# A two-layer graph network on one core: the gather of segment maxima joins the message stage, quarter-end rows are spread by TensorE, and the node columns go from 100 to 98

### What does this kernel compute?

```python
h = relu(layernorm(x))                                     # (12500, 64)
m = relu([h[dst], h[src] - h[dst]] @ W1 + b1) @ W2 + b2    # layer 0, one row per edge
x = x + where(isfinite(segment_max(m, dst)), ..., 0)
h = relu(layernorm(x))
e = [h[src], edge_attr] @ W1a + b1a                        # layer 1, one row per edge
e = relu(batchnorm(e)) @ W2a + b2a
s = segment_sum(e, dst)
x = x + relu(batchnorm([h, s] @ W1b + b1b)) @ W2b + b2b
```

### What was edited?

1. **Blocks 2 and 3 become one block.** The barrier between them goes. POOL's list runs from the last sender gather straight into the gathers of the maxima, now 14 steps (`NSTEP3`) of 7 columns (`NB3`) into four buffers (`MS`). SP counts stored steps of the edge pass in `blocks_out` (`confirm`, lag 5). Ahead of each gather step POOL loads a number, `blocks_needed`, and waits for that many. Block 1 works the number out: where the last edge of the step's columns and that of the step before lie in the same quarter, it is the edge's step in that quarter plus 1, otherwise 104. With 17 edges to a node, a step of 7 columns covers 15,232 edges, so the first three steps ask for about 30, 60 and 90 and the fourth, which crosses a quarter's end, for 104. The index copy is gone.
2. **PE spreads the quarter-end rows.** Block 1 keeps 0/1 factors (`mid_of`, four to a column) and gates. At the start of the block PE turns `mid_of` (14 transposes of 28 rows) and ACT copies it out. After the last store SP loads the three quarter-end rows onto 28 partitions. DVE makes `mid_rhs` from them in four operations, and one matmul of 28x128 by 28x448 per step gives the value of every node in PSUM. The five operations of lines 873 and 877 are gone.
3. **DVE's node operations have one input in PSUM.** `with_mid` now lies in the PSUM tensor `send_t`, the spread rows in `ps_msg`.
4. **98 columns.** `NI` 100 becomes 98, `NB` in block 1 10 becomes 14, `NS` 5 becomes 7 (14 steps, before 20), `NC` in block 6 5 becomes 7 (14 steps, before 20).
5. **In place.** The maxima are stored into `recv_edges`. `entries` moves into a part of `node_sums`.

```diff
-    NI = 100
+    NI = 98
-    NB = 10
+    NB = 14
-    NS = 5
+    NB3 = 7
+    NSTEP3 = NI // NB3
+    NS = 7
-    max_edges = dram("max_edges", (EP, C))
+    max_edges = recv_edges
...
+                ends = column_end[:, NB3 - 1::NB3]
+                once.inc(nc.vector.memset(quarter_of[:, 0:1], 0.0))
+                once.link(nc.vector.tensor_scalar(quarter_of[:, 1:], ends, EQ - 0.5, None, ALU.is_gt))
...
+                once.link(nc.vector.tensor_scalar(blocks_needed[:, :], block_f[:, :], float(QB), None, ALU.add))
...
-                pipeline(sp, QB, U, [(3, store), (0, load)])
-                for s in range(U):
-                    sp.wait_ge(stored[s], 64 * (QB // U))
+                def confirm(r, s):
+                    sp.wait_ge(stored[s], 64 * (r + 1))
+                    sp.sem_inc(blocks_out, 1)
+
+                pipeline(sp, QB, U, [(3, store), (0, load), (5, confirm)])
+                for b in range(3):
+                    last = (b + 1) * EQ - 1
+                    sp.dma_start(mid_max[:, b, :], max_edges[last:last + 1, :].rearrange("a c -> (a c)").partition_broadcast(KMID)).then_inc(mid_in, 16)
...
+                def gather_max(r, s):
+                    k = r * MS + s
+                    needed = pool.value_load(blocks_needed[0:1, k:k + 1], min_val=1, max_val=QB)
+                    pool.wait_ge(blocks_out, needed)
+                    pool.sem_inc(pool_passed, 1)
+                    at_least(pool, max_used, k - MS + 1)
+                    for i in range(NB3):
+                        col = k * NB3 + i
+                        pool.indirect_dma_start(out=max_in[:, s, i, :], out_offset=None, in_=max_edges,
+                                                in_offset=bass.IndirectOffsetOnAxis(ap=end_row[:, col:col + 1], axis=0)).then_inc(max_got[s], 16)
...
+                def spread_mid(r, s):
+                    k = r * 4 + s
+                    at_least(pe, max_used, k - 3)
+                    nc.tensor.matmul(of_mids[s], mid_of_t[:, k * P:(k + 1) * P], mid_rhs[:, :, :].rearrange("p i c -> p (i c)"),
+                                     start=True, stop=True).then_inc(mid_spread, 1)
...
-                    for b in range(3):
-                        part = with_mid[:, :, :] if b == 0 else at_mid[:, b - 1, :, :]
-                        join_chain.inc(nc.vector.tensor_tensor(part, mid_max[:, b, :].unsqueeze(1).broadcast_to([P, NB, C]),
-                                                               spans_mid[:, b, cols].unsqueeze(2).broadcast_to([P, NB, C]), ALU.add))
...
+                    at_least(dve, mid_spread, k + 1)
+                    at_least(dve, max_got[s], 16 * NB3 * (r + 1))
+                    nc.vector.tensor_tensor(with_mid, max_in[:, s, :, :], of_mids[s].rearrange("p (i c) -> p i c", c=C), ALU.max).then_inc(max_used, 1)
                     at_least(dve, max_used, k + 1)
+                    join_chain.link(nc.vector.tensor_tensor(with_mid, with_mid, b2_all[:, :].unsqueeze(1).broadcast_to([P, NB3, C]), ALU.add))
+                    join_chain.link(nc.vector.tensor_tensor(with_mid, with_mid, has_edge[:, cols].unsqueeze(2).broadcast_to([P, NB3, C]), ALU.mult))
+                    join_chain.link(nc.vector.tensor_tensor(nodes[:, cols, :], nodes[:, cols, :], with_mid, ALU.add))
...
-            NC = 5
+            NC = 7
```

More of the change, by code:

```diff
@@ L136, in gnn_kernel @@
     OUT_OF_RANGE = 1.0e6
-    assert 3 * P < NBLK <= 4 * P and N < PAD_DST and NGRP <= 1024
+    assert 3 * P < NBLK <= 4 * P and N < PAD_DST and NGRP <= 1024 and SSTEP == 2 * NSTEP and NB // 2 <= 8
     def dram(name, shape, dt=F32):
@@ new lines, in _, with by_step @@
+                    once.link(nc.vector.scalar_tensor_tensor(out=spans[:, b, :], in0=node_f[:, :], scalar=mids_f[:, b, 1:2],
+                                                             in1=spans[:, b, :], op0=ALU.is_equal, op1=ALU.mult))
+                def by_step(row):
+                    return row.rearrange("p (k i) -> p k i", i=NB3)
+                once.link(nc.vector.tensor_tensor(both[:, :, :], spans[:, 0:2, :], spans[:, 1:3, :], ALU.mult))
+                for b in range(2):
+                    once.inc(nc.vector.tensor_tensor(mid_of[:, :, b, :], by_step(spans[:, b, :]), by_step(both[:, b, :]), ALU.subtract))
@@ new lines, in _ @@
+                once.link(nc.vector.tensor_copy(mid_of[:, :, 2, :], by_step(spans[:, 2, :])))
+                once.link(nc.vector.tensor_tensor(both[:, 0, :], spans[:, 0, :], spans[:, 1, :], ALU.max))
+                once.link(nc.vector.tensor_tensor(both[:, 0, :], both[:, 0, :], spans[:, 2, :], ALU.max))
+                once.link(nc.vector.tensor_scalar(mid_of[:, :, 3, :], by_step(both[:, 0, :]), -1.0, 1.0, ALU.mult, ALU.add))
+                for b in range(4):
+                    once.inc(nc.vector.tensor_scalar(above[:, b:b + 1], part_f[:, :], b * NB3 - 0.5, None, ALU.is_gt))
@@ new lines, in _ @@
+                once.wait()
+                once.link(nc.vector.tensor_tensor(of_mid[:, :], above[:, 0:3], above[:, 1:4], ALU.subtract))
+                for b in range(2):
+                    once.inc(nc.vector.tensor_tensor(chained[:, b:b + 1], mids_f[:, b, 0:1], mids_f[:, b + 1, 1:2], ALU.is_equal))
+                once.wait()
+                once.link(nc.vector.tensor_tensor(chained[:, 2:3], chained[:, 0:1], chained[:, 1:2], ALU.mult))
+                once.inc(nc.vector.scalar_tensor_tensor(out=gates[:, 0:1], in0=of_mid[:, 1:2], scalar=chained[:, 0:1], in1=of_mid[:, 0:1],
+                                                        op0=ALU.mult, op1=ALU.add))
```

222 lines of the change are left out of this document (128 added, 94 removed).

### What did one profiled run look like?

How to read it: one execution, slowest core, us unless ns; L and a number is a source line. 1 busy time by engine, 2 the same in 40 slices (tenths; PEclk the granted TensorE clock), 3 DMA queues, 4 the chain that set the end, 5 groups by cost and what they waited for, 6 DMA issues and landing times. The chain is left out here.

```text
span 5881.6 us, 27215 instructions
## 1 busy us (share of the span) xinstructions
PE 2132.4 (36%) x6371; PEld 1168.9 (20%) x6371; DVE 2407.0 (41%) x3005; ACT 1147.2 (20%) x1966; POOL 3763.8 (64%) x3772
## 2 busy tenths in 40 slices
PE   2012222222222222220144344444444344457776
PEld 1001101111010111100022222222222222235555
DVE  5324444444444444446322222222222222259995
ACT  6100000000000000000111111111111111148884
POOL 5667777777777777776666666666666666621112
PEclk9986666566666656665566665666666666668887
DMA  9523323233333333331233333333333333359993
GB/s 352 174 61 82 79 72 80 72 80 75 77 79 73 79 72 80 73 75 38 49 99 88 98 99 88 88 98 88 98 88 99 98 88 98 91 215 423 424 421 124
DMA packets 352728, 710.63 MB, mean 121 GB/s; under 512 B 147428, under 2 KB 219082, under 8 KB 305875
## 3 DMA queue, kind: packets, MB, share of 16 engines
q1 hardware_dynamic: 206708, 573.33, 27.7%
q0 software_dynamic: 119328, 128.91, 11.0%
q10 hardware_dynamic: 26534, 6.66, 0.5%
HBM read 363.85 MB, written 344.74 MB: 120 GB/s over the span
## 5 line engine op out<-in xcount | busy, mean ns | idle before, releaser
L721 POOL DMA_INDIRECT hid<-send_table,node_sums x1664 | 1748.7, 1051 | 554.5 <-issue 554.5
L981 POOL DMA_INDIRECT pairs<-norm_table,node_sums x1664 | 1570.5, 944 | 793.6 <-issue 476.0
L735 PE MATMUL ps_msg<-hidden,w_quarters 128*128 128x512 f32 x832 | 612.3, 904 | 1858.5 <-ACT hidden L748 1171.7
L1001 PE MATMUL ps_hid<-pairs_t,w1a 128*128 128x512 f32 x832 | 684.4, 917 | 1211.5 <-ACT pairs_t L1033 620.3
L1085 DVE TENSOR_SCALAR hid<-ps_hid,vec 128x512 f32<-128x512 f32 x416 | 311.3, 748 | 1743.5 <-DMA mid_row<-recv_table,mid_idx 972.6
L735 PEld LDWEIGHTS ps_msg<-hidden,w_quarters 128*128 128x128 f32 x832 | 237.2, 300 | 2233.0 <-ACT hidden L748 1231.7
L775 DVE STREAM_TRANSPOSE send_t<-hid 128x1024 f32<-128x1024 f32 x104 | 131.0, 1259 | 1274.6 <-DMA hid<-send_table,node_sums 1274.6
L1033 ACT COPY pairs_t<-ps_pairs 128x512 f32<-128x512 f32 x416 | 244.1, 587 | 1721.2 <-remote 1369.2
L748 ACT ACTIVATE hidden<-joined 128x1024 f32<-128x1024 f32 x104 | 109.9, 1056 | 2358.2 <-DMA entries<-dst_groups,group_idx 1236.4
L1218 DVE TENSOR_TENSOR_SCAN total<-ps_mask,total,hid 128x1024 f32<-128x1024 f32 x208 | 488.7, 2350 | 48.7 <-PE ps_mask L1168 26.1
L1001 PEld LDWEIGHTS ps_hid<-pairs_t,w1a 128*128 128x128 f32 x832 | 180.6, 270 | 1296.5 <-ACT pairs_t L1033 661.1
(11 more groups left out here) (163 smaller groups left out, 1949.7 us busy)
## 6 DMA issues: line engine op xcount, KB each, us to landing
hid_edges<-hid SPq DMA_DIRECT2D x104, 1024.0 KB
hid<-hid_edges SPq DMA_DIRECT2D x104, 1024.0 KB
hid_edges<-rows SPq DMA_DIRECT2D x104, 1024.0 KB
recv_edges<-node_sums SPq DMA_DIRECT2D x52, 1024.0 KB
hid<-recv_edges SPq DMA_DIRECT2D x416, 128.0 KB
max_edges<-hid SPq DMA_DIRECT2D x416, 128.0 KB
edge_in<-in_edge_attr_dram SPq DMA_DIRECT2D x415, 128.0 KB
hid<-send_table,node_sums POOLq DMA_INDIRECT x1664
```

Source lines behind the costliest of these rows:

```text
L721: pool.indirect_dma_start(out=send_in[:, s, j * C:(j + 1) * C], out_offset=None, in_=send_table, in_offset=bass.IndirectOffsetOnAxis(ap=sr ...
L735: mm = nc.tensor.matmul(ps_msg[k % M][:, d, :], w2_quarters[:, b, d, :], hidden[:, s % 2, b, :], start=b == 0, stop=b == BANDS - 1)
L981: pool.indirect_dma_start(out=pairs[:, s, j, 0:C], out_offset=None, in_=norm_table, in_offset=bass.IndirectOffsetOnAxis(ap=src_cols[:, k / ...
L1001: nc.tensor.matmul(ps_hid[s % 2][:, :], w1a[:, :], pairs_t[:, s % 2, :], start=True, stop=True).then_inc(multiplied, 1)
```

### What were the times without the change?

| | |
|---|---|
| three runs | 5370.35, 5362.03, 5359.89 us; median 5362.03 |
| profiled execution, first to last instruction (span) | 5881.6 us |
| profiled execution outside that span | not given by the page |
| busy of the span: PE, DVE, ACT, POOL | 36%, 41%, 20%, 64% |
| first gather of block 2, of block 3, of block 4 | 343.8, 2678.5, 2853.8 us |
| first operation of block 6 | 5791.5 us |

### What happened to the run time?

Change in run time: -1.2%.

| | before | after |
|---|---|---|
| median of the runs, us | 5360.96 (5359.58 to 5370.35) | 5296.94 (5296.33 to 5297.68) |
| ratio | 1 | 0.9879, 95% interval 0.9866 to 0.9893 |
| predicted | | 5299 (own range 5288 to 5308, 80% range up to 5320) |

The change saves 64.0 us. The profiled execution of the change has a span of 5294.6 us, as long as its runs; that of before stood 520 us above its own, so the kernel before was profiled once more (first experiment, span 5357.9 us). Stage by stage these two compare as follows, in us; the times are those of first and last instructions in the timelines.

The account below looks back on a forecast made before the run. POOL, mostly making gather descriptors, was taken as busiest, 64% of the span. For a run, 5362.0 less 57.9 (joined region) and 5.3 (the rest) gave 5298.8, predicted as 5299 us; own range 5288 to 5308, 80% range up to 5320.

Parts of the forecast that it names:

- The joined region: Last sender gather to first gather of block 4: 137.0 us in a run against 194.9 before, 57.9 us less.
- the wait ahead of the first gather: POOL between the last sender gather and the first gather of a maximum: nearly vanishes, no wait for stored steps in a run.
- the gathers with their pauses: POOL's gathers of maxima: 98 at 1.248 us make 122.3 us, against 158.7 us before.
- the tail: Between the last gather of maxima and the first of block 4: 14.4 us instead of 16.65, from seven columns instead of ten.
- The split between trace and run: Two sums: 5809.7 us for the trace, 5298.8 for a run; some 506 us in two places taken as added by profiling.
- PE's lateness: End of block 2: the scan waiting for PE's rows expected some 12.1 us earlier in a run than in the trace.
- the stretch: Block 3's gathers, 1269 ns instead of 944: expected to go wholly with one input in PSUM; at most 32 us left.
- the second rival: Joined region: stretch stays in part, norm operations or PSUM writes hold POOL up, 13 us in 14 steps, 5312; chance 0.08.
- the rule quoted in the prediction: From the Trainium skill: DVE instructions in a 2-port perf mode or with two SBUF inputs contend with GpSimd.
- Block 1: Two scatters fewer take off 2.5 us; stretched scatters and register loads add 1.5 us; the added DVE operations are covered.
- Block 6: 90.1 us to the end in the trace: 2% fewer columns take off 1.8 us, longer steps about even at its ends.
- Blocks 4 and 5: Two gathers go from the end of block 5, since both pad columns wait for the last chunk: 2.5 us less.

Follow-up runs that it names:

- first experiment: The kernel before, unchanged, run and profiled once more: one run of 5359.7 us, span 5357.9 us.
- Experiment 4: The kernel before with the columns alone changed (98, steps of 14 and 7 in block 1, of 7 in block 3 and 6): 5342.3 us, ratio 0.9964.
- Experiment 3: The change with `with_mid` in SBUF instead of PSUM: 5298.7 us, ratio 0.9884.
- experiment 9: The change with DVE computing the scatters' indices ahead of its wait for the fills: 5270.4 us, ratio 0.9827.
- experiment 2: The change, but every gather step of maxima waits for all 104 stored steps: 5318.1 us, ratio 0.9919.

### Why was the prediction right, and where its parts were not?

**The joined region** was predicted at 137.0 us for a run and took 135.7. Its three parts each came out: the wait ahead of the first gather 20.4 us to 0.3 (19.6 to 0.3 predicted), the gathers with their pauses 158.3 to 122.1 (158.7 to 122.3), the tail 16.7 to 13.4 (16.65 to 14.4). The first node step at 25.5 us was put at 26. DVE caught up with the gathers at its ninth step, one or two earlier than predicted. The tail was a microsecond too long in the sum. From the start of DVE's last step on it fell from 13.8 to 11.6 us, as predicted; the rest is that the last gather's rows were there 1.8 us after its end instead of 2.9. Experiment 4 has 1.8 too, so it came with the columns; why, no run shows.

**The split between trace and run** was the step on which the rest hung. Taking 12.1 us off for PE's lateness, and 520 in all as the profile's own, is borne out: the second profile of before has stores of block 2 from 380.3 to 2426.5 us, within 0.4 us as far apart as the change's from 374.9 to 2421.5. One reading of the first trace was wrong: "POOL scatters without a pause from 193.4 on". It had three pauses of 3.2 to 3.8 us there, which the second profile of before does not have; nothing in the sum rested on them.

**Why the stretch goes.** The prediction gave it to the operand's place: "Two inputs in SBUF", or one in PSUM. Experiment 3 shows that this would have hardly mattered for `with_mid`. What counts is whether a gather starts under an operation with two SBUF inputs, and how long that operation, or the unbroken row of such operations, still lasts. Of the 32.2 us of stretch in the kernel before, 23.2 fell on gathers that started under the five operations with the quarter-end rows: 18.5 under the three additions, which stand in such a row, and 4.7 under the maxima. They are gone because PE spreads the rows. The other 8.8 us lay under L879 and L884, whose second input is now in PSUM. No run joins the blocks and keeps the five operations, so what the spreading gives by itself is read from the profile of before and not measured. The price of the second rival, 1 us of loss for 1.7 us of operations, came from the earlier trace rows and is no price at all, as experiment 3 shows: it would have been 12 to 16 us and was 2.

The Trainium skill, SBUF — State Buffer, section Who interferes with whom, says, of DVE instructions in a 2-port mode, that whoever issues first gets the pair of SBUF ports that DVE and POOL share "for the whole instruction", and that issue order, not shape, decides who blocks. The traces agree for operations with two SBUF inputs where DVE is first: the gather ends 0.82 us after the operation. With no wait between DVE's operations the pair is in nine of ten steps not given up between them (2.90 us, against 1.43 with gaps of 0.04). Where the gather is first they do not show that DVE is blocked: in experiment 3 an operation that starts 0.01 us behind a gather takes 0.64 us beside it, against 0.62 elsewhere.

The norm's one-input operations on 64 columns, by which the rule quoted in the prediction would hold gathers up, do not hold gathers up here: a gather that starts under L224 takes 0.94 us in the change even with 0.26 us of the operation to go, and at most 0.96 in any of the 14 steps.

**Block 1 was mis-sized:** -5.3 us instead of -1.0. "The loop of 14 steps instead of 20 has to end by the start of the scatters" had the wrong thing as the limit. Busy times and DMA share of the kernel before, in the windows up to the end of the fills:

```profile
100.00:150.00 50.00, 15.34 (x100) 12.68 (x100) 43.21 (x227) 31.96 (x67) 37.74 (x40) 1.00 0.99 394
150.00:182.00 32.00, 1.18 (x4) 0.93 (x4) 3.29 (x15) 0.00 (x0) 0.00 (x0) 1.00 0.99 398
```

The last three columns are PE's granted clock (1.00 is 2.4 GHz, 0.50 is 1.2), the share of time in which the DMA engines are busy, and GB/s. The fills keep them at 99%, and they land at 185.0 us before and at 182.1 after, while the loop was through at 158.7 and 156.2. So the loop has 26 us to spare, and what the columns gave there is 2.9 us of earlier fills; why the fills end earlier, with two gathers of `entries` fewer and the first fill 0.4 us sooner, is not settled by that. The columns do it, since experiment 4 has them at 182.0 us. The other 2.5 are the two scatters, as predicted. The added chain of DVE (I had 10 us for it) shows nowhere in the first sender gather, and neither do the 1.5 us that I had for stretched scatters and register loads: a scatter takes 983 ns before and after. That the idle 26 us stood in both profiles is what experiment 9 used.

**Block 6 was wrong in sign:** +2.2 us instead of -1.8, and about 1.4 of the 4.0 between them are not the columns' doing, as shown below. Nine profiles with 98 columns have 89.4 to 91.0 us, mean 90.5; three with 100 have 88.6, 88.6 and 90.0. The step that failed is "Longer steps cost at its ends about what their fewer starts give back". The windows up to the batch statistics, up to the last products, those, and the rest, before and then after:

```profile
5269.30:5307.40 38.10, 34.33 (x180) 24.08 (x180) 31.99 (x60) 13.85 (x20) 25.04 (x20) 0.94 0.02 3
...
5311.10:5353.50 42.40, 42.40 (x199) 42.40 (x200) 16.48 (x37) 16.98 (x19) 0.00 (x0) 0.50 0.29 66
5353.50:5357.90 4.40, 0.47 (x3) 0.28 (x2) 1.29 (x3) 0.00 (x0) 0.00 (x0) 0.50 0.42 94
```

```profile
5203.80:5243.50 39.70, 34.90 (x154) 22.49 (x154) 31.20 (x43) 12.68 (x14) 23.48 (x14) 0.91 0.01 3
...
5247.00:5288.60 41.60, 41.58 (x195) 41.60 (x196) 14.50 (x25) 14.30 (x13) 0.00 (x0) 0.50 0.29 63
5288.60:5294.60 6.00, 0.47 (x3) 0.28 (x2) 1.69 (x3) 0.00 (x0) 0.00 (x0) 0.50 0.46 99
```

The products are PE's and go with the columns, 42.4 to 41.6 us. The end, through which one step passes alone from engine to engine, is 1.6 us longer with steps of 7. The first part is 1.6 us longer too, but mostly for another reason: PE's granted clock rises from 1.2 to 2.4 GHz 4.4 us after the block's start in the profile of before and 7.5 us after it in the change, with PE at its first products from 1.3 and 1.7 us on. In the profile of experiment 2, also with steps of 7, it rises at 4.9 us, and the same part takes 38.4 us:

```profile
5226.90:5265.30 38.40, 33.59 (x154) 21.97 (x154) 31.17 (x42) 12.68 (x14) 23.50 (x14) 0.94 0.01 3
```

All twelve profiles fall into this order. Where the clock rises within 5 us of the block's start, the block takes 88.6 us with 100 columns (two profiles) and 89.4 or 89.5 with 98 (two); where it rises after 7 us, 90.0 with 100 (one) and 90.6 to 91.0 with 98 (seven). So the columns cost 0.8 to 0.9 us here, where 1.8 of gain was forecast, and the later clock 1.4. Whether longer steps make the late rise more frequent, so few profiles do not show. The 2% was taken of the whole block, where it applies to half of it.

**Blocks 4 and 5** were to lose the 2.5 us of two gathers. The end of block 5 did: from SP's last store to block 6 it took 21.4 us (5247.9 to 5269.3) and now 18.5 (5185.3 to 5203.8). But the stretch ahead of it differs between executions by more than that (2663.4 to 2667.0 us for blocks 4 and 5 together in the eleven profiles of these runs), so it cannot be seen in one pair.

The errors cancel: 4.3 and 1.7 us too little gain in block 1 and the region, 2.2 and 4.0 too much in blocks 5 and 6. That the sum came out within 0.1 us in the profiles and within 2 us in the runs is luck; its terms were right to about 4 us.

### What carries over to other kernels?

When POOL makes descriptors, look at the gathers that are longer than the rest and at what DVE ran when they started: an operation with two SBUF inputs holds a gather that starts under it until it has ended, an unbroken row of them mostly until the row has ended, and a wait between them lets it in. A single operation of 0.8 us cost from nothing to 0.6 us here, by where the gathers started. Where a producer stage ends and a gather stage begins, a count of finished steps and a number per step let the gathers start while the last steps are under way, worth their full length as long as the consumer is faster than POOL and there are buffers for what it starts late. Ask of every wait what stands behind it that does not need it: the 26 us of block 1 were in the profile before and after, and gave 40% as much as the whole change by moving a few lines.

### What did the runs show of the hardware?

- A gather that starts while DVE runs an operation with two SBUF inputs ends 0.81 to 0.83 us after that operation, or after the unbroken row of them, has ended: 1.28, 1.41, 1.49, 2.90 us instead of 0.94. An operation with 0.12 us or less to go does not lengthen it (0.94 us under L979 and L981 in experiment 3). The row did not hold in the first step of the kernel before, where the gather was let in behind the first of three additions (1.52 us).
- An operation that starts 0.4 us or more after the gather does not lengthen it (L981 in experiment 3), nor did one that started 0.01 us after it (2470.58, under the gather of 2470.57, 0.94 us). It looks as if the descriptor making needs what it shares with DVE only for a moment at its start; that moment was not measured by itself.
- With one of the two inputs in PSUM no gather was held: ten started under L980 in the change and ten under L977 in experiment 3, which writes to SBUF, all at 0.94 or 0.95 us.
- DVE's additions and multiplications of 448 elements took 0.62 to 0.63 us with `with_mid` in PSUM (632 ns for L978, 620 for L980) and 0.62 to 0.64 with it in SBUF; the maximum ahead of them took 0.61 to 0.78 us (mean 0.66) and 0.61 to 0.62.
- Scatters with a transfer of 1 MB after another under way (DMA share 1.00 from 162 to 182 us in experiment 9) took POOL about as long as others: the 16 of them 986 ns on average, against 983 for the scatters of the change, which all start after the fills.
